# Four graph layers on one core: scatters of the second edge order moved between stages, and records that carry weights

### What is the reference?

```python
edge_index = jnp.stack([src, dst])
h = jnp.maximum(_layernorm(x), 0.0)
x = x + _L0_gnn_ref(h, ...)   # twice: mean of h[src] by dst @ w_l.T + h @ w_r.T + b
h = jnp.maximum(_layernorm(x), 0.0)
x = x + _L1_gnn_ref(h, ..., edge_type_8)
#   scores = leaky(h_all[type, src] . attn_src + h_all[type, dst] . attn_dst)
#   out = segment_sum(softmax by dst of scores * h_all[type, src], dst)
h = jnp.maximum(_layernorm(x), 0.0)
x = x + _L2_gnn_ref(h, ..., edge_type_11)
#   w = alpha[edge_type_11]; support = h @ weight
#   out = segment_sum(w * support[dst], src) + segment_sum(w * support[src], dst) + bias
h = jnp.maximum(_layernorm(x), 0.0)
x = x + _L3_gnn_ref(h, src, dst, ...)   # attention with 2 heads, then a linear layer
```

### What does the change do?

`SHARE` goes from 4 to 2, so the relational attention issues 104 by-source scatters and not 208; the other 104 go to `l1x` 8, `l1f` 10, `n1` 2 more, `n2` 30, `l2p` 44, `l3f` 6 and `l3w` 4. Layer three's weights are prepared between layer two's projection and its sums, and not ahead of layer three. The fourth word of a by-source record is now the weight of the edge, made in the sort; the records are unpacked in layer two's first sum, in four pieces, and not in its normalization. The load of the by-destination weights moves to layer two's projection. The projection of a SAGE layer loads its own rows in two parts (14 and 35 buckets), and ScalarE waits for each part, where VectorE waited for the whole.

```diff
-SHARE = 4
-ASIDE = {"e0": 26, "s0p": 90, "s1p": 90, "n1": 30, "l1p": 300, "l1d": 38}
+PIECES = 4
+OWN_PARTS = ((0, 2), (2, NI))
+SHARE = 2
+ASIDE = {"e0": 26, "s0p": 90, "s1p": 90, "l1x": 8, "l1f": 10, "n1": 32, "l1p": 300, "l1d": 38, "n2": 30, "l2p": 44, "l3f": 6, "l3w": 4}
...
+                def weigh_types(out):
+                    nc.vector.tensor_scalar(out, t11[:, :], 0.0, alpha[:, 0:1], ALU.is_equal, ALU.mult)
+                    for r in range(1, R11):
+                        nc.vector.tensor_scalar(match[:, :], t11[:, :], float(r), alpha[:, r:r + 1], ALU.is_equal, ALU.mult)
+                        dve.drain()
+                        nc.vector.tensor_tensor(out, out, match[:, :], ALU.add)
+                        dve.drain()
...
-                    nc.vector.tensor_copy(records[:, :, 3], t11[:, :])
+                    if k == 0:
+                        nc.vector.tensor_copy(records[:, :, 3], t11[:, :])
+                    else:
+                        weigh_types(records[:, :, 3].bitcast(F32))
...
-def unpack(nc, dve, records, alpha, scratch, out):
...
-    for r in range(R11):
-        nc.vector.tensor_scalar(scratch[:, :], records[:, :, 3], float(r), alpha[:, r:r + 1], ALU.is_equal, ALU.mult)
-        dve.drain()
-        nc.vector.tensor_tensor(out.weight[:, 0:T], out.weight[:, 0:T], scratch[:, :], ALU.add)
-        dve.drain()
+def unpack(nc, records, out, at):
+
+    n = T // PIECES
...
+    nc.vector.tensor_copy(out.other[:, at:at + n], records[:, :, 0])
+    nc.vector.tensor_copy(out.local[:, at:at + n], records[:, :, 1])
+    nc.vector.tensor_copy(out.weight[:, at:at + n], records[:, :, 3].bitcast(F32))
...
 def gather_sum
...
+                for q in range(PIECES if unpacked else 0):
+                    if q:
+                        sp.wait_ge(piece_out, q)
+                    sp.dma_start(records[:, :, :], c.rec_src_d[0:P * T, :].rearrange("(p t) f -> p t f", p=P)
+                                 [:, q * (T // PIECES):(q + 1) * (T // PIECES), :]).then_inc(piece_in, 16)
...
+                for q in range(PIECES if unpacked else 0):
+                    dve.wait_ge(piece_in, q * 16 + 16)
+                    unpack(nc, records, unpacked, q * (T // PIECES))
+                    dve.drain().then_inc(piece_out, 1)
...
 def project
...
+                for h, (i, e) in enumerate(OWN_PARTS if own else ()):
+                    sp.dma_start(own[1][:, i * U:e * U, :],
+                                 own[0][i * U * P:e * U * P, :].rearrange("(b p) d -> p b d", p=P)).then_inc(own_in[h], 16)
...
-                with nc.scalar.Fori(0, NI) as i:
+                for h, (first, end) in enumerate(OWN_PARTS):
+                    if own:
+                        act.wait_ge(own_in[h], 16)
+                    with nc.scalar.Fori(first, end) as i:
...
 def layer2
...
-    with Box(nc, "l2u") as box:
-        records = box.sb("records", [P, T, 4], I32)
...
-                        (by_dst.weight[:, :], c.weight_d),
...
-                  meanwhile=lambda dve: unpack(nc, dve, records, alpha, scratch, by_src))
+    normalize(nc, "n2", c, x, acc)
...
-                      (bias[:, :], row_bias(a["L2_gnn_bias"], D))],
+                      (bias[:, :], row_bias(a["L2_gnn_bias"], D)), (by_dst.weight[:, :], c.weight_d)],
...
+        prepare3()
-        gather_sum(nc, "l2d", c, by_dst, by_dst.rel_other, support_d, acc, D, weighted=True, shift=3)
+        gather_sum(nc, "l2d", c, by_dst, by_dst.rel_other, support_d, acc, D, weighted=True, shift=3, unpacked=by_src)
```

More of the change, by code:

```diff
@@ L105, in _, with sort_edges @@
             nc.vector.tensor_scalar(c.node[:, :], c.diff[:, 0:1], -1.0, None, ALU.mult)
-def sort_edges(nc, c, ends, t8_d, t11_d, rec_d, pads_d, todo_d, by_dst, by_src,
+def sort_edges(nc, c, ends, t8_d, t11_d, alpha_d, rec_d, pads_d, todo_d, by_dst, by_src,
                x, x_d, h0_d, fresh):
@@ L174, in sort_edges @@
         guess = box.sb("guess", [P, NB], I32)
+        alpha = box.sb("alpha", [P, R11])
+        alpha_in = box.sem("alpha_in")
         with nc.Block() as block:
@@ L186, in _ @@
                     sp.dma_start(d.rearrange("(p t) f -> p t f", p=P), pads[:, :, :]).then_inc(padded, 16)
+                sp.dma_start(alpha[:, :], alpha_d.rearrange("r o -> o r").broadcast_to([P, R11])).then_inc(alpha_in, 16)
                 for src, dst in node_rows(x_d, x):
@@ L388, in _ @@
                 tile_buckets(0, by_dst)
+                dve.wait_ge(alpha_in, 16)
                 place(1, todo[:, 0:CE, :])
@@ L453, in statistics @@
     dve.drain()
-def unpack(nc, dve, records, alpha, scratch, out):
[L458 to L462, removed]
-    dve.drain()
-    for r in range(R11):
-        nc.vector.tensor_scalar(scratch[:, :], records[:, :, 3], float(r), alpha[:, r:r + 1], ALU.is_equal, ALU.mult)
-        dve.drain()
-        nc.vector.tensor_tensor(out.weight[:, 0:T], out.weight[:, 0:T], scratch[:, :], ALU.add)
-        dve.drain()
+def unpack(nc, records, out, at):
+    n = T // PIECES
+    if at == 0:
+        nc.vector.memset(out.local[:, T:T + G], -1.0)
+        nc.vector.memset(out.weight[:, T:T + G], 0.0)
+        nc.vector.memset(out.other[:, T:], 0)
+    nc.vector.tensor_copy(out.other[:, at:at + n], records[:, :, 0])
+    nc.vector.tensor_copy(out.local[:, at:at + n], records[:, :, 1])
+    nc.vector.tensor_copy(out.weight[:, at:at + n], records[:, :, 3].bitcast(F32))
 def hold(engine, sem, count, held):
@@ L483, with gather_sum @@
     pass
-def gather_sum(nc, tag, c, order, index, table, acc, width, weighted=False, count=False, clear=True, load=(), fresh=None, shift=0):
+def gather_sum(nc, tag, c, order, index, table, acc, width, weighted=False, count=False, clear=True, load=(), fresh=None, shift=0,
+               unpacked=None):
     cols = width + (1 if count else 0)
@@ L513, in gather_sum @@
         got = box.sem("got")
+        if unpacked:
+            records = box.sb("records", [P, T // PIECES, 4], I32)
+            piece_in, piece_out = box.sem("piece_in"), box.sem("piece_out")
         with nc.Block() as block:
@@ L752, in transpose_weights, with _ @@
                   for fc in range(w_d.shape[1] // P) for oc in range(w_d.shape[0] // P)]
+        bring, scatter = scatter_part(c, box, ASIDE.get(tag, 0))
         with nc.Block() as block:
+            @block.gpsimd
+            def _(pool):
+                scatter(pool)
             @block.sync
             def _(sp):
+                bring(sp)
                 for k, (w_d, _) in enumerate(pairs):
@@ L772, in _, with project @@
                     nc.vector.tensor_copy(dst, turned[n % 2][:, 0:P]).then_inc(copied, 1)
-def project(nc, tag, c, sources, weights, cols, finish, before=None, load=None, store=()):
+def project(nc, tag, c, sources, weights, cols, finish, before=None, load=None, store=(), own=None):
     chunks = sum(n for _, n, _ in sources)
@@ L786, in project @@
             box.sem(n) for n in ("ready", "staged", "turned", "copied", "product", "finished", "got", "stored"))
+        own_in = [box.sem(f"own_in{h}") for h in range(len(OWN_PARTS))]
         bring, scatter = scatter_part(c, box, ASIDE.get(tag, 0))
@@ L809, in _ @@
                 act.wait_ge(ready, 1)
-                with nc.scalar.Fori(0, NI) as i:
[L811 to L820, removed]
+                for h, (first, end) in enumerate(OWN_PARTS):
+                    if own:
+                        act.wait_ge(own_in[h], 16)
+                    with nc.scalar.Fori(first, end) as i:
+                        for u in range(U):
+                            b = i * U + u
+                            act.wait_ge(copied, b + (U - 2))
+                            at = 0
+                            for k, (src, n, scale) in enumerate(sources):
+                                a = src[:, bass.ds(b, 1), 0:n * P].rearrange("p o d -> p (o d)")
+                                last = nc.scalar.activation(stage[:, u % 4, at:at + n * P], a, ACT.Copy,
+                                                            scale=1.0 if scale is None else scale[:, bass.ds(b, 1)])
+                                last.then_inc(staged, 1)
+                                at += n * P
             @block.tensor
@@ L1546, in sage @@
                 [wlT[:, 0, :], wlT[:, 1, :], wrT[:, 0, :], wrT[:, 1, :]], D, finish, before=before, store=store,
-                load=[(bias[:, :], b_d.rearrange("(o d) -> o d", o=1).broadcast_to([P, D])),
-                      (h[:, :, :], own_d.rearrange("(b p) d -> p b d", p=P))])
+                load=[(bias[:, :], b_d.rearrange("(o d) -> o d", o=1).broadcast_to([P, D]))], own=(own_d, h))
 def fold_attention(nc, tag, c, lhs, attn_ds, heads, width, dst):
@@ L1802, in layer1, with layer2 @@
         on_vector(nc, "l1d", c, [(x, c.x_d.rearrange("(b p) d -> p b d", p=P))], divide)
-def layer2(nc, c, a, x, acc, by_dst, by_src):
+def layer2(nc, c, a, x, acc, by_dst, by_src, prepare3):
     support_d = nc.dram_tensor("support", [NPAD, D], F32).ap()
```

(48 more changed lines are left out.)

### Where does the old version spend its time?

One profiled execution on the slowest core, in us unless ns is written; L12 is line 12 of the kernel. 1 busy time (PEld: TensorE's weight loads), 2 busy tenths in 40 slices (PEclk: granted clock), 3 DMA queues, 4 the chain that ended last, 5 costly groups with the idle time before them and its releaser, 6 DMA issues. The chain is left out here.

```text
span 9534.4 us, 121953 instructions
## 1 busy us (share of the span) xinstructions
PE 4706.1 (49%) x20884; PEld 3548.1 (37%) x20885; DVE 3963.1 (42%) x12018; ACT 1818.2 (19%) x5072; POOL 6589.0 (69%) x6566
## 2 busy tenths in 40 slices
PE   0000046654655566785555553555555555255554
PEld 0000034443544445343444332444444444244443
DVE  7782045454311113335666665222222221555554
ACT  0000000000100001214555553000000000255552
POOL 2787777777577774677777772677767777277771
PEclk9999987777777777897777776777777777655555
DMA  1001044445333333233333342333343334233333
GB/s 49 2 3 35 2 133 149 151 150 133 113 104 105 104 104 82 101 134 103 101 100 102 99 99 62 103 105 105 105 93 105 105 105 99 70 78 79 77 80 69
DMA packets 432724, 880.93 MB, mean 92 GB/s; under 512 B 147558, under 2 KB 251492, under 8 KB 425444
## 3 DMA queue, kind: packets, MB, share of 16 engines
q0 software_dynamic: 276352, 607.67, 25.0%
q1 hardware_dynamic: 156004, 269.31, 8.3%
HBM read 767.69 MB, written 108.83 MB: 92 GB/s over the span
## 5 line engine op out<-in xcount | busy, mean ns | idle before, releaser
L540 POOL DMA_INDIRECT g_rows<-h,g_idx x1664 | 1638.5, 985 | 560.4 <-issue 506.2
L598 PE MATMUL g_part<-g_rows,g_hot 128*128 128x257 f32 (+1 forms) x3328 | 1225.1, 548 | 902.7 <-DMA g_rows<-h,g_idx 898.9
L598 PEld LDWEIGHTS g_part<-g_rows,g_hot 128*128 128x128 f32 x3328 | 933.8, 288 | 1162.0 <-issue 953.2
L1033 POOL DMA_INDIRECT k_x<-l_rows,l1a_idx x832 | 934.0, 1123 | 268.0 <-issue 251.0
L1033 POOL DMA_INDIRECT k_x<-l_rows,l3a_idx x832 | 837.8, 1007 | 371.5 <-issue 235.9
L211 POOL DMA_INDIRECT rec_dst<-so_rec_ring,so_addr_ring x781 | 825.1, 1056 | 385.8 <-issue 240.0
L540 POOL DMA_INDIRECT l2d_rows<-support,l2d_idx x832 | 788.5, 948 | 386.1 <-issue 252.5
L540 POOL DMA_INDIRECT l2r_rows<-support,l2r_idx x832 | 788.7, 948 | 279.5 <-issue 252.5
L1168 PE MATMUL l1a_part<-k_x,l1a_hot 128*128 128x264 f32 x1664 | 658.0, 520 | 548.9 <-DVEq L1361 352.9
L598 PE MATMUL l2r_part<-l2r_rows,l2r_hot 128*128 128x256 f32 x1664 | 605.8, 543 | 456.3 <-DMA l2r_rows<-support,l2r_idx 456.3
L598 PE MATMUL l2d_part<-l2d_rows,l2d_hot 128*128 128x256 f32 x1664 | 599.8, 539 | 462.4 <-DMA l2d_rows<-support,l2d_idx 462.4
(11 more groups left out here) (416 smaller groups left out, 7965.8 us busy)
## 6 DMA issues: line engine op xcount, KB each, us to landing
g_keyrow<-edge_keys SPq DMA_DIRECT2D x104, 512.0 KB, 3.9
l_rows<-l1p_out SPq DMA_DIRECT2D x49, 1056.0 KB
g_rows<-h,g_idx POOLq DMA_INDIRECT x1664, 2.8
l1a_local_row<-edge_locals SPq DMA_DIRECT2D x52, 512.0 KB
l3a_local_row<-edge_locals SPq DMA_DIRECT2D x52, 512.0 KB
k_x<-l_rows,l1a_idx POOLq DMA_INDIRECT x832
l2d_rows<-support,l2d_idx POOLq DMA_INDIRECT x832, 2.7
l2r_rows<-support,l2r_idx POOLq DMA_INDIRECT x832, 2.7
```

The source lines that it names most:

```text
L540: pool.indirect_dma_start(out=rows[:, j, u, 0:width], out_offset=None, in_=table, in_offset=bass.IndirectOffsetOnAxis(ap=idx[:, j, u:u + 1 ...
L598: nc.tensor.matmul(flat(part[:, bass.ds(buckets[u] % RUNS, 1), 0:cols]), hot[:, j, u, :], rows[:, j, u, 0:cols], start=False, stop=True, s ...
L1033: pool.indirect_dma_start(out=rows[:, slot * GA + u, :], out_offset=None, in_=table, in_offset=bass.IndirectOffsetOnAxis(ap=idx[:, j, u:u ...
```

### How fast was the old version?

| | us |
|---|---|
| median of 3 runs | 9540.3 |
| the profiled execution's own time | 9536.19 |
| its span in the trace | 9534.4 |
| GpSimd busy | 6589.0 (69%) |
| TensorE matmuls busy | 4706.1 (49%) |
| VectorE busy | 3963.1 (42%) |
| ScalarE busy | 1818.2 (19%) |

### What happened to the run time?

Faster: a run takes 1.2% less time than it did.

The changed kernel takes 9420.4 us, the median of 4 runs (9416.7 to 9427.5), and the kernel before beside it 9538.3 us (4 runs). The ratio is 0.9878, 95% interval 0.9861 to 0.9895: 118 us less. The span in the trace goes from 9534.4 to 9416.3 us.

What follows compares the result with a forecast made beforehand. The prediction took GpSimd's full queue in the relational attention as the bound. Its terms, -121 (scatters) - 32 (split rows) + 10 + 2 (prices) - 2 (unpacking), gave -143 us, so 9397 us, between 9370 and 9430.

Steps and rivals of the forecast that it cites:

- the main mechanism: Relational attention: GpSimd's own queue is full, so taking 104 of 208 scatters out of it, 1.26 us each, gives 131 us.
- The 10 us taken off for the next limit: Relational attention: ScalarE's queue starts message groups 23.4 us apart against GpSimd's 25.3, so 131 us becomes minus 121.
- The split of the own rows: SAGE projections: ScalarE's first block waits about 7 us and not 23.7, 16 us in each of two layers, minus 32 us.
- The price of the scatters where they went: Layer three's folding grows from 6.8 to about 12 us and the small stage behind it as much: plus 10 us.
- plus 2 us for a load: Layer two's projection: the by-destination order's weights are now waited for ahead of it, plus 2 us.
- The unpacking of the by-source records: Layer two's normalization: the unpacking that ended it finished about when ScalarE did, so moving it gives minus 2 us.
- The making of the weights in the sort: Sort: VectorE has slack behind 781 scatters, so the added work costs 0.
- The strongest way to the other side: Attention's VectorE, TensorE and ScalarE chain already sets 27.8 us a group, moved scatters are exposed: about 9640 us; slower 0.015.

### Why the prediction came out as it did

The forecast was 9397 us between 9370 and 9430, and the measured time is 9420.4 us. The direction and the main mechanism were right. The change is 118 us and not 143: two terms of the sum were mis-sized by 16 and 8 us, and a third by 4.5 us. The smaller differences nearly cancel, and one of them, 5.2 us less in the first sum, whose code is unchanged, is luck.

- **The main cause.** 104 of 208 scatters left GpSimd's queue in the relational attention, which had no free time: gathers, scatters and their issue filled 1443 of 1450 us. With the share of scatters alone put back, the kernel took 9512.4 us, and that stage 1513.7 us, as before the change, against 1408.1 us. So 105 us of the gain are made in this stage, and 92 us are left of them when the price elsewhere is paid.
- **The engine that is busiest.** Perfetto Trace Analysis, section Identifying the Most-Contended Engine, of the Trainium skill, says that the engine with the highest occupancy is the one to optimize first. For this step the trace agrees (GpSimd is busy 69% of the span, and its gathers in that stage wait 1.5 us for TensorE). For the next step the measurement decides otherwise: in the changed kernel GpSimd is still the busiest there (1034 of 1345 us, VectorE 903 us), and with its other 104 scatters taken away too the kernel takes 9416.2 us, no different from 9420.4 us.
- **The 10 us taken off for the next limit.** The forecast took 131 us for the scatters that left the queue and 10 us off for the next engine's pace. This is the step that missed most: 26 us were lost. The limit was read from the last groups, whose messages start 23.4 us apart when GpSimd is done. In the steady state it is 25.7 us: with no scatters in the stage, the 52 groups take 1338.8 us from first gather to last, and the changed kernel is nearly there with 1342.7 us. ScalarE needs 1.28 us for each tile's bank where it waits for nobody, 20.5 us for the 16 of a group, with its other operations on top. With the clearing of banks left out as well, a group falls to 24.9 us, and TensorE's wait for ScalarE from 291.4 to 33.7 us of an 1100 us stretch. So from 1451.1 us the change could win 112 us; it won 108 us, and 3 us of them are lost behind the last gather. GpSimd's row shows the same: of the 133.5 us that its scatters gave up, its gathers took 34.7 us back, 14 us in waits and issue and 20.5 us because each of them took longer.
- **The split of the own rows, forecast at minus 32 us.** Each of the two SAGE projections loads its own rows in two parts, so that its first block waits for 14 of 49 buckets. That gave 27.5 us. The first part took 9.8 us and not 7 us. With the rows loaded in one part again, the kernel took 9445.2 us. Perfetto Trace Analysis, section DMA Optimizations, of the Trainium skill, says that splitting a DMA into smaller chunks may allow some of it to start sooner; the trace agrees, with a first block 9.8 us after the issue, where it was 23.7 us.
- **The price of the scatters where they went, forecast at plus 10 us, and plus 2 us for a load.** It was 9.7 us, nearly all for ten scatters: folding layer three's attention takes 12.0 us with six and 5.8 us without, and the stage behind it 8.6 us with four and 5.9 us without. With all 104 moved scatters left out, the kernel took 9409.6 us. The 2 us for the load of layer two's weights ahead of its projection aren't seen in the stretch as a whole.
- **The unpacking of the by-source records, moved from layer two's normalization to its first sum, minus 2 us.** That the old one ended about with ScalarE fits: the stretch with layer two's normalization is 3.0 us shorter, and the new one in four pieces leaves the sums as they were (2108.9 and 2108.6 us).
- **The making of the weights in the sort, forecast at 0.** The sort ends 8.0 us later. VectorE's slack there doesn't help, as its operations slow GpSimd's scatters: 836.1 us of busy time against 825.1 us. With the weights left out of the sort it ended at 1216.9 us, as before.
- **The strongest way to the other side**, in which GpSimd only fills time that the attention's chain sets anyway, would have given 9640 us. That the chain sets the time was wrong for the first 104 scatters and right for the 104 that are left; and the moved ones cost 9.7 us where they went, not 131.

What stays open: what sets the 24.9 us a group. There TensorE waits most for VectorE, and VectorE for TensorE (156.8 us in the same stretch); no run took anything from VectorE in that stage. The first sum, whose code is the same, took 1123.5 to 1141.0 us in the traces of eight kernels, so its 5.2 us less in the changed kernel aren't explained. Nor are the 3.9 us more of the last attention.

### What carries over to other kernels?

Relieving an engine whose rows fill the whole stage pays only until its load falls to the next engine's pace. Read that pace from steady groups in the middle of the stage and not from its drained tail, where engines no longer hand buffers round. In this stage the second half of the scatters is free where it is, so the best share should be the one at which the two paces meet; only 4, 2 and none a group were run. Work moved under a dense stage is free only if the stage lasts longer than the load of its data, its issue and its landing: 94 scatters went under long stages for some 2 us, ten under short ones for 9 us.

### What did the runs show of the hardware?

VectorE slows indirect DMAs of GpSimd with operations on other data. The timeline of the changed kernel shows two gathers of 1.97 us among others of 0.95 us, and then two of VectorE's operations at that time:

```profile
4833.30 1.00 POOL L1072 DMA_INDIRECT k_x<-l_rows,l1a_idx  x1 [0.30 <-issue]
4834.60 1.97 POOL L1072 DMA_INDIRECT k_x<-l_rows,l1a_idx  x1 [0.30 <-issue]
4836.88 0.95 POOL L1072 DMA_INDIRECT k_x<-l_rows,l1a_idx  x1 [0.30 <-issue]
4838.13 1.97 POOL L1072 DMA_INDIRECT k_x<-l_rows,l1a_idx  x1 [0.30 <-issue]
4840.40 0.95 POOL L1072 DMA_INDIRECT k_x<-l_rows,l1a_idx  x1 [0.30 <-issue]
```

```profile
4832.26 4.63 DVE L1407 TENSOR_TENSOR k_x<-k_x 128x1024 f32<-128x1024 f32 x4 [1.32 <-ACT k_x L1100]
...
4838.06 2.36 DVE L1280 TENSOR_TENSOR l1a_hot<-k_iota,k_local 128x1024 f32<-128x1024 f32 x2 [0.20 <-issue]
```

From 4400 to 5400 us, 100 of some 700 indirect DMAs took over 1.5 us. All 100 ran beside one of these two operations, the weighting of the rows (68) or the making of one-hot tiles (32), which read two tensors in SBUF, the on-chip memory; of the 480 that ran beside none of the two, the longest took 1.45 us, beside a shorter operation that also reads two. An operation of the same kind, shape and length points to what matters, as it reads one of its two inputs from PSUM, the memory that TensorE writes:

```profile
L1302 DVE TENSOR_TENSOR l1a_picked<-l1a_ps_near,l1a_typed 128x1024 f32<-128x1024 f32 x52 | 63.7, 1225 | 8.1 <-PE l1a_ps_near L1163 3.8
```

75 of the DMAs ran beside it, and none took over 1.08 us. How many are delayed goes by the groups and not by the DMAs: 95 of 718 before the change and 100 of 611 with no scatters in the stage, about 2.6 a group each time. Before the change none of the 95 was a scatter, so the scatters that left took no delay along, and the mean gather didn't get shorter.

SBUF — State Buffer, section Who interferes with whom, of the Trainium skill, says that a VectorE instruction with two SBUF inputs contends with a GpSimd instruction that reads SBUF. These DMAs read their indices there, and the trace agrees; a remark of the same section, that a probe saw no `tensor_tensor` stall a DMA, is not borne out for these indirect DMAs, at 1.97 us against 0.95. That this is also what the 21 operations in the sort do to the scatters is likely, by the 10.5 us, and wasn't taken apart.
